# SA2.0's queries projected right behind its keys after the scan, its keys written from ScalarE's queue, shift rows of SA2 copied by ScalarE

**Profile.** The page is one execution under the profiler, slowest core; times in us unless marked ns, Lnnn a source line. Parts: engine busy times, 40 slices in busy tenths (PEclk is TensorE's granted clock), DMA queues, the critical chain, the costliest instruction groups (busy, mean ns, idle before and its releaser), DMA issues.

```text
span 625.2 us, 10448 instructions
## 1 busy us (share of the span) xinstructions
PE 549.7 (88%) x3946; PEld 287.8 (46%) x3946; DVE 308.9 (49%) x810; ACT 266.4 (43%) x578; POOL 123.8 (20%) x123
## 2 busy tenths in 40 slices
PE   4899888999988788999999999878888899799884
PEld 3665543346455243555555555544433334244332
DVE  4846488876267532000000000667577894577772
ACT  1246545564433353333333332255615557046553
POOL 9314500011020105910000000035711002010000
PEclk9999998999888988999999998679998999979997
DMA  5711310000220110000000000230140010200000
GB/s 152 290 52 41 79 53 25 2 2 2 77 51 0 43 35 0 2 1 0 1 2 1 0 1 0 78 79 3 18 86 22 15 19 1 43 1 21 7 11 10
DMA packets 41473, 20.78 MB, mean 33 GB/s; under 512 B 19462, under 2 KB 40511, under 8 KB 41280
## 3 DMA queue, kind: packets, MB, share of 16 engines
q1 hardware_dynamic: 38550, 15.42, 10.2%
q10 hardware_dynamic: 2872, 4.68, 2.1%
HBM read 6.54 MB, written 0.79 MB: 12 GB/s over the span
## 4 chain that ended last, share of the span: by engine, by line
PE 56%; DVE 22%; issue 6%; DMA 6%; ACT 5%; SPq 3%; POOL 1%; DVEq 0%; ACTq 0%; POOLq 0%
PE st_ps L923 13%; DVE rowmax L1278 13%; PE st_ps L942 8%; PE st_ps L878 6%; PE o_ps L915 5%; PE ring L842 5%; PE ring L1007 2%; PE ring L819 2%; SPq L738 2%; ACT probs_e L1111 2%; PE ring L1018 2%; DMA z_scratch<-attn 2%; DMA q_pack<-qp 2%; DVE shift_p L1286 1%; PE ring L967 1%
## 5 line engine op out<-in xcount | busy, mean ns | idle before, releaser
L1278 DVE TENSOR_REDUCE rowmax<-ring 128x1 f32<-128x512 f32 (+1 forms) x288 | 183.5, 683 | 37.0 <-PE ring L842 27.4
L1111 ACT ACTIVATE probs_e<-st_ps 128x1024 f32<-128x1024 f32 x144 | 144.7, 1024 | 93.9 <-PE st_ps L878 78.0
L923 PE MATMUL st_ps<-dist_sb,idb_sb 128*128 128x512 bf16 x268 | 104.4, 397 | 0.0
L1224 ACT ACTIVATE w_sb<-st_ps 64x2 f32<-64x2 f32 x255 | 42.1, 165 | 92.2 <-PE st_ps L942 92.1
L842 PE MATMUL ring<-k_odd,q_pack 96*128 96x256 bf16 (+1 forms) x224 | 64.0, 341 | 14.6 <-issue 4.8
L942 PEld LDWEIGHTS st_ps<-w_sb 64*64 64x64 f32 x508 | 47.7, 131 | 59.2 <-ACT w_sb L1224 59.2
L942 PE MATMUL st_ps<-w_sb 64*64 64x2 f32 x508 | 69.4, 204 | 0.4 <-ACT w_sb L1224 0.4
L1458 DVE TENSOR_TENSOR w_sb<-w_sb 64x512 f32<-64x512 f32 x1 | 0.7, 682 | 135.5 <-ACT w_sb L1224 135.5
L1497 POOL TENSOR_TENSOR rs<-ve,half 128x2 f32<-128x2 f32 x20 | 14.1, 704 | 263.7 <-DVE ve L1349 199.5
L878 PE MATMUL st_ps<-q_pack,k_odd 128*128 128x256 bf16 x320 | 54.8, 285 | 3.0 <-ACT probs_e L1111 2.2
L842 PE MATMUL ring<-k_even,q_pack 96*128 96x512 bf16 x128 | 46.4, 389 | 5.6 <-DVE rowmax L1278 3.6
(11 more groups left out here) (188 smaller groups left out, 662.3 us busy)
## 6 DMA issues: line engine op xcount, KB each, us to landing
q_pack<-qp SPq DMA_DIRECT2D x72, 64.0 KB, 2.0
k_even<-kp SPq DMA_DIRECT2D x24, 128.0 KB
k_odd<-kp SPq DMA_DIRECT2D x24, 128.0 KB, 2.4
w_sb<-in_w ACTq DMA_DIRECT2D x1, 2048.0 KB
k_odd<-kp SPq DMA_DIRECT2D x18, 64.0 KB
tok_sb<-in_toks ACTq DMA_DIRECT2D x1, 832.0 KB, 7.2
q_pack<-shift_t SPq DMA_DIRECT2D x35, 4.0 KB
ctxT_sb<-in_ctx_t SPq DMA_DIRECT2D x1, 512.0 KB, 6.3
```

The lines of the kernel that those rows point to most:

```text
L923: nc.tensor.matmul(st_ps[1][:, 0:512], idb_sb[:, :], dist_sb[:, :, :].rearrange("p t k -> p (t k)"), start=True, stop=True)
L1111: nc.scalar.activation(probs_e[n % 3][:, :], st_ps[n % 2][:, :], ACT.Exp, scale=exp_scale(STEPS[n][0])).then_inc(exp_done, 1)
L1224: nc.scalar.activation(G[:, t, :], scan_ps[:, (t - 1) * B:t * B], ACT.Silu).then_inc(scan_g, 1)
L1278: nc.vector.tensor_reduce(rowmax[gi % 2][:, qt, j0:j0 + n], src[:, :].rearrange("p (h k) -> p h k", h=n), AX_X, ALU.max)\
```

**Timings so far.**

| what | value |
|---|---|
| time, median of 3 runs | 621.46 us (621.2 to 622.25) |
| profiled execution | 627.03 us, span 625.2 us |
| busy share PE / DVE / ACT / POOL | 88% / 49% / 43% / 20% |
| granted TensorE clock, mean | 0.948 of full speed |
| 384 to 403 us: PE busy, granted clock | 18.22 of 19.00 us, 0.56 |
| 403 to 425 us: PE busy, granted clock | 16.85 of 22.00 us, 0.84 |
| 425 to 450 us: PE, ACT busy, granted clock | 22.54 and 15.45 of 25.00 us, 1.00 |
| `q_pack<-qp` DMA, issue to landing | 2.0 us |
| the scan's last state is added on VectorE | at 383.08 us |

**Computes.**

```python
# block 0: SA0 (ALiBi bias), CA0 on the context, gated feed-forward
x = _layernorm(x + sa, ln1_g, ln1_b)
x = _layernorm(x + ca, ln2_g, ln2_b)
x = _layernorm(x + ff, ln3_g, ln3_b)
# block 1: CA1 (8 heads), then the scan
x = residual + _mha(x, base_n, W_qkv, b_qkv, W_o, b_o)
U = (xn @ W_in.T + b_in) @ Bmat
def step(s, u_t):
    s = jax.nn.silu(s @ A.T) + u_t
    return (s, s)
_, states = jax.lax.scan(step, jnp.zeros((builder_state.shape[0], S), U.dtype), U.transpose(1, 0, 2))
x = residual + jnp.einsum('tbs,sh->bth', states, Cmat) + mod[:, None, :]
# block 2: SA2 and CA2 (16 heads; SA2's weights cut to a triangle behind the softmax)
a = jax.nn.softmax(qk, axis=-1)
if apply_triu:
    a = a * jnp.triu(jnp.ones((s, s), a.dtype))
z = _merge_buggy(jnp.einsum('bhqk,bhkd->bhqd', a, v))
x = _ln(resid + z, g, be)
# ... feed-forward; block 3: CA3 with a mask, and the output
return rmsnorm(query + out, g_out)
```

**Modification.** Five things change in what the list is made from and in what the engines run. The shift rows of all groups of SA2 are direct (before: only the first two of unit 6 and none of unit 7). `kload` of unit 6 is issued from ScalarE's DMA queue, not from SP's. New precedences put `qproj` of unit 6 behind its key split and ahead of both `vproj`, of the context's turn `cT` of unit 10 and of `qproj` of unit 7, and `kproj` of unit 7 behind the query split; others put the last drain of units 0, 2, 6 and 8 ahead of the second step of the next unit, and one `finish` behind a `tokd`. A one-column Silu is run at the last drain ahead of the scan and a one-column Exp behind the scan, each into an otherwise unused tile. The three filler matmuls on TensorE behind the shift of the first group of units 4, 5, 8 and 10 are gone.

```diff
 def direct(gi):
-    return GROUPS[gi][0] in AFTER_GAP and GROUPS[gi][1] == 0 or GROUPS[gi] == (6, 1)
+    return GROUPS[gi][0] in AFTER_GAP and GROUPS[gi][1] == 0 or UNITS[GROUPS[gi][0]][0] in (SA2,)
...
-        "kload": [("ACT" if item == ("kload", 0) else "SP", 3.9), ("DMA", 2.2)],
+        "kload": [("ACT" if item in (("kload", 0), ("kload", 6)) else "SP", 3.9), ("DMA", 2.2)],
...
+    for u in (0, 2, 6, 8):
+        line([("step", STEP_AT[(GROUP_AT[(u + 1, 0)], 1)])], ("drain", last_group(u)))
+    line([("tokd", 8, "b"), ("finish", GROUP_AT[(9, 2)])])
...
+    for u in (6, 7):
+        line([("qproj", 6), ("vproj", u)])
+    line([("qsplit", 6), ("kproj", 7)])
+    line([("kload", 6), ("vproj", 6)])
+    line([("qproj", 6), ("cT", 10)])
+    line([("ksplit", 6), ("qproj", 6), ("qsplit", 6), ("qproj", 7)])
...
-                elif kind == "kload" and item != ("kload", 0):
+                elif kind == "kload" and item not in (("kload", 0), ("kload", 6)):
...
                 elif kind == "shift":
                     shift(item[1])
-                    if GROUPS[item[1]][1] == 0 and GROUPS[item[1]][0] in BETWEEN:
-                        dense(3, STEPS_AHEAD[item])
...
                     nc.scalar.activation(o_sb[gi % 2][:, :], o_ps[:, 0:T], ACT.Copy).then_inc(o_taken, 1)
+                    if gi == GROUP_AT[(5, 1)]:
+                        nc.scalar.activation(table[:, 0:1], half_b[:, 0:1], ACT.Silu)
...
+                elif item == ("kload", 6):
+                    act.wait_ge(keys_split, KSPLITS.index(6) + 1)
+                    act.wait_ge(late_cleared, 2)
+                    for n in range(TERMS):
+                        act.dma_start(k_term(6, n)[:, 0:16 * T].rearrange("p (h t) -> p h t", t=T), kp[KSPLITS.index(6) % 2][:, K_TERM[n], 0:T]).then_inc(k_landed[6], 16)
...
                         nc.scalar.activation(G[:, t, :], scan_ps[:, (t - 1) * B:t * B], ACT.Silu).then_inc(scan_g, 1)
+                    nc.scalar.activation(table[:, 1:2], half_b[:, 0:1], ACT.Exp)
```

More of the change, by code:

```diff
@@ L433 @@
         _uses[_k] += 1
-STEPS_AHEAD = {item: sum(i[0] == "step" for i in SCHED[:n]) for n, item in enumerate(SCHED) if item[0] in ("scores", "dense", "shift")}
+STEPS_AHEAD = {item: sum(i[0] == "step" for i in SCHED[:n]) for n, item in enumerate(SCHED) if item[0] in ("scores", "dense")}
 IN_CHAIN = {"stats", "pow", "norm", "tokd", "zadd", "outmul"}
@@ L531, in build_program @@
         q_scale = sb("q_scale", [128, 1])
+        table = sb("table", [128, 2])
         half_b = sb("half_b", [128, 4])
```

**Outcome.** The edit cost 1.4% of the run time.

The changed kernel is slower. Against the kernel before on the same chip the ratio was 1.0141 (95% interval 1.0115 to 1.0167; medians 629.97 and 621.33 us), and on a second occasion 1.0079 (1.0041 to 1.0118; the plain medians there, 629.3 and 623.0 us, lie 1.0% apart). Executions in which the scan ran at the lower of the clock's two levels, some 75 us longer, occur with every kernel here and are left out of all comparisons (with the one among the first four of the changed kernel, their median is 630.65 us).

The account below looks back on a forecast made before the run. It took one chain from scan to SA2's first scores as the bound: projections, splits, DMA issue and landing, TensorE nearly always busy. 2.5 + 0.2 + 0.8 - 1.0 gave 2.5 us gained: 619.0 us, range 615.5 to 622.5.

Parts of the forecast that it names:

- the term for the drains: Units' earlier drains and the missing filler matmuls, most of which ran while ACT copied shift rows: 0.8 us won together.
- the strongest rival: SA2: longer copies hold PSUM banks, each group takes 0.65 us more, scores still wait, list reshuffled: 623.5 us; slower 0.22.
- Queries issued 3.5 us sooner: Behind the scan, unit 6's query writes start about 0.5 us behind its keys, near 392.9 instead of 396.4 us.
- 2.5 us won at SA2's first scores: Between scan and SA2's first scores: of at most 3.5 us, 2.5 counted, one unit 10 projection expected behind the scores.
- the case in which little under 1 us is won: Unit 10's value and key projections, 2.08 and 1.71 us, both stay ahead of SA2's first scores.
- Direct rows cost 1 us: Four groups ahead of unit 6's store, 0.25 us each: ACT's copy 0.36 to 1.01 us, eight transposes for two.
- Table loads 0.2 us: Exp and Silu table loads around the scan, mostly hidden already: 0.2 us won together.

**Why the prediction was wrong.**

It forecast 619.0 us, 2.5 us faster; the kernel came out slower by 0.8% in one comparison and 1.4% in the other, some 5 to 9 us. The largest loss that an experiment isolates comes from what the new precedences did to the order of everything else: a collision on SP's queue ahead of the scan, worth 2.0 us. (A unit is one layer of one batch.) The scheduler rebuilds the whole list greedily, and the new precedences for the drains of units 0 and 2 (a drain moves a group's sums out of PSUM) alone change it from the first attention layer, SA0, on. In the new order six key writes of unit 8 (128 KB each, needed about 260 us later) go out right ahead of unit 5's six query writes, on which TensorE is waiting. With nothing changed but those two loads exchanged on SP, the kernel took 627.3 us beside 629.3 us on the same chip, 2.0 us less, and the traces of this pair agree: 6.34 us from the split of the queries to the first scores in place of 8.45. This is not the whole loss: with the two loads exchanged the kernel was still slower than the kernel before, by ratios of 1.0044 and 1.0067 on two chips, 3 to 4 us, and for that part a cause is argued below and not shown.

The step that failed is the term for the drains. "Earlier drains and the missing filler matmuls" stood in the sum as a gain of 0.8 us, as if a precedence moved one item; a reshuffled list was named only in the strongest rival, 623.5 us, together with longer copies that hold their PSUM banks. What the runs showed in its place is the reordered list with its 2.0 us collision.

The DMA goes by this rule: SP issues in program order, so the ready queries waited for 3.94 us of key issues to end, about 1.1 us past their own time; behind those keys the last of the writes landed 3.5 to 3.9 us after issue in place of 2.0. The Trainium skill says in "DMA: Bandwidth & Descriptors" (Queues, rings and completion order) that SP and ACT own one row of rings each and that each DMA engine consumes descriptors in ring order; the landing times of this case agree.

Point by point:

- **Queries issued 3.5 us sooner: right.** They started 9.71 us behind the scan's end in place of 13.34, with the keys on ACT's queue in parallel.
- **2.5 us won at SA2's first scores: wrong, 0.4 us** in the first pair of traces, and between 1.3 us won and 0.7 us lost in four further traces with the same list behind the scan. The forecast itself named the case in which little under 1 us is won, and that happened in another form. Unit 10's key projection went behind the scores as hoped, but a new precedence holds unit 6's value projection behind the key load, and ACT emptied no bank while it issued keys until 399.3 us. TensorE then had 5.2 us of projections left at a granted clock of 0.50, the lower level, up to the scores at 405.10. The transfer had become faster than the engine that it feeds.
- **Direct rows cost 1 us: not shown either way.** The forecast priced the longer copy and the eight transposes. In the changed kernel's chain of waits from 413 to 452 us only one copy of shift rows stands, of a group that was direct before too; the eight transposes of the six new groups all stand there, 0.54 to 0.61 us each, where two took 0.27. With the old list ahead of the scan, and the rows by DMA, a row stood behind unit 10's keys and took 4.66 us to land, and the rest behind the scan took 247.9 us; with direct rows it took 243.8, but in another execution 247.1.
- **Table loads 0.2 us: plausible, not separated.** They moved to idle stretches of ACT.
- **Drains and fillers 0.8 us won: wrong for the drains.** They were priced as local moves, and they rearranged the list instead. With the old list ahead of the scan and all else changed the ratio was 1.0049, with the new one 1.0079 and 1.0141 on other occasions. The fillers were not tried alone.
- **Where the rest went.** Behind the scan the new list needs 243.5 to 243.8 us in four of the five traces with it and direct rows, and 242.2 in the one trace of the kernel before: 1.4 to 1.6 us more, although in these four its first exponential comes 1.1 to 2.4 us sooner. (In the fifth it needs 247.1 us, and the first exponential comes 0.2 us sooner.) SA2 gives it back: from the first group of unit 7 to the second it takes 8.3 us, before 5.1. Unit 10's key projection, and its two subtractions on GpSimd, now lie inside SA2, and the drain of unit 6 comes ahead of unit 7's second step. SA2's last exponential starts 71.9 us behind the scan in the changed kernel and 66.6 before, 5.3 us later; work that moved into SA2 no longer stands behind it, and 3.7 us of this come back by the end.

Unit 10's subtraction is seen in the timeline of the changed kernel, and then a triangle (SA2's weights cut behind the softmax):

```profile
427.82 1.15 POOL L1540 TENSOR_TENSOR kp<-kf,kp 128x512 bf16<-128x512 f32 x1
427.84 1.16 DVE L1308 SCALAR_TENSOR_TENSOR shift_p<-rowmax,shift_p 128x8 bf16<-128x8 f32 x1
...
433.51 1.27 POOL L1550 TENSOR_TENSOR probs_m<-probs_e,tri_sb 128x512 f32<-128x512 f32 x1 [0.92 <-PE o_ps L922]
433.57 1.25 DVE L1306 TENSOR_SCALAR shift_p<-rowmax 128x8 bf16<-128x8 f32 x1 [0.20 <-DVE rowmax L1298]
```

Two tiny VectorE operations, 0.17 us each elsewhere, last until the GpSimd operation that began just before them is over, on the chain that makes the shift rows: 2.1 us together. Most of this is not new. In the kernel before the same subtraction met the same VectorE operation further ahead, between SA2's first scores and its first exponential:

```profile
406.06 1.15 POOL L1520 TENSOR_TENSOR kp<-kf,kp 128x512 bf16<-128x512 f32 x1 [0.80 <-ACT kp L1184]
406.20 1.04 DVE L1288 SCALAR_TENSOR_TENSOR shift_p<-rowmax,shift_p 128x8 bf16<-128x8 f32 x1
```

There a second one, at 439.82 us, took 1.10 us; after the change there is a third, of 0.78 us at 444.27. All sixteen such operations of SA2 together took 4.76 us before and 5.47 us after, 0.7 us more. The move also explains why the first exponential gained 1.3 us where the scores gained 0.4: the 0.87 us that the operation at 406.20 lost are gone from that stretch. That this, the later projection and the earlier drain make up SA2's loss is argued from the traces; none was undone alone.

What stays open is the size of the rest. The collision (2.0 us by times) and the stretch behind the scan (1.5 us by traces) make 3.5 us. The second comparison, 0.4 to 1.2%, holds that, though its medians lie 6.3 us apart; of the first, 1.4%, some 5 us stay without a cause. Single executions scatter by as much as is missing: two traces of the same changed kernel reached the end of the scan 3.7 us apart, with a granted clock of 0.95 and 0.97 over the first 250 us, and the kernel with the old list ahead of the scan, without the fillers of units 4 and 5, reached it at 380.84 us (granted clock 0.97) where the kernel before, with the same list there, took 383.08 (0.95).

**What to carry to other kernels.**

A precedence given to a greedy list scheduler is not a local edit: before pricing it, compare the order of every in-order queue from the first position that differs, and look for bulk transfers with slack that now stand ahead of a small one on which an engine waits. When a transfer is made shorter, look at once for what its consumer still has ahead of the use; here TensorE still had 5.2 us of projections ahead of the scores. When an operation seems slow in the trace after a change, look for it in the trace before as well, wherever it stood there: of 2.1 us of VectorE stalls only 0.7 were new. And take a second trace before reading 3 us out of the difference of two: here two traces of one kernel lay 3.7 us apart.

**What the runs showed of the hardware that was not expected.**

A VectorE operation on 128x8 elements, 0.17 us by itself, took 1.16 and 1.25 us when a GpSimd operation on 128x512 had begun 0.02 and 0.06 us ahead of it, and ended 0.03 to 0.04 us behind that one; in the kernel before, one that began 0.14 us behind a GpSimd operation took 1.04 us and ended 0.03 us behind it. The Trainium skill states in "SBUF — State Buffer" (SBUF: two separate sides) that the two engines share a port pair as an exclusive lock, held for the whole instruction, and that the later one blocks, where the VectorE operation has two SBUF inputs (against a GpSimd operation that reads SBUF) or runs in a two-port mode. The rows of 1.16 and 1.04 us, with two SBUF inputs, agree; the one of 1.25 us has a single input, and no row here shows in which mode it ran.

The 64 KB query writes landed 2.0 us after issue with a free queue, and up to 3.9 us with six 128 KB writes issued just ahead; a 4 KB row took 4.66 us behind a key load, 1.8 us alone.
